# A recommender head in tiles of 128 rows: the hidden layers taken tile by tile, the first in fp32r parts, and the last two tiles stored in pieces

### What is the reference?

```python
users, items = interactions[:, 0], interactions[:, 1]          # 2048 pairs
x = concatenate([users_emb_w[users], items_emb_w[items]], 1)   # 2048 x 64
h = relu(x @ w1.T + b1)                                        # 64 -> 128
h = relu(h @ w2.T + b2)                                        # 128 -> 128
head_in = concatenate([one_hot(items, 1250), h], 1)            # 2048 x 1378
return sigmoid(head_in @ w_head.T + b_head)                    # 2048 x 1250
```

### What was edited?

- The hidden layers of all tiles are taken one tile at a time. The transpose of tile t + 2 stands on TensorE between the second and the last of the fp32r passes with hidden parts of tile t.
- VectorE splits each tile's embedding into a high part (rounded to fp32r) and the remainder, side by side in 128 columns. One transpose of 128 x 128 turns both, and the first layer becomes two fp32r matmuls over 128 rows, with the high and the low part of w1, each loaded twice, one below the other. VectorE makes those parts of w1 once.
- The bias passes of tiles 0 and 1 move ahead: the first between the transpose and the first layer of tile 0.
- ScalarE copies the hidden weights to PSUM as well, and VectorE's subtraction that makes their low part reads one operand from there.
- On ScalarE the two hidden layers of tile t + 1 come before the sigmoid of tile t - 1.
- Tile 14 is added, passed through the sigmoid and stored in two halves; of the three pieces of tile 15, ScalarE issues the last store itself.
- The bias is split on 10 partitions of 125 values instead of 125 partitions of 10.

```diff
--- before
+++ after
...
     LAST = TILES - 1
-    BP = 125
+    BP = 10
     BC = N // BP
     chunks = [(c, min(BANK, N - c)) for c in range(0, N, BANK)]
+    halves = [(0, N // 2), (N // 2, N - N // 2)]
     BANKS = len(chunks)
...
-
-    groups = [(0, 1), (1, 1)] + [(t, PAIR) for t in range(PAIR, TILES, PAIR)]
-    GROUPS = len(groups)
...
-        w1T_sb = sb("w1T_sb", [K1, H1], F32)
+        w1T_f = sb("w1T_f", [2 * K1, H1], F32)
+        w1T_hi = sb("w1T_hi", [2 * K1, H1], F32R)
+        w1T_lo = sb("w1T_lo", [2 * K1, H1], F32R)
...
-        embT = sb("embT", [K1, PAIR * P], F32)
-        h1T = sb("h1T", [H1, PAIR * P], F32)
-        h2T_f = sb("h2T_f", [H2, PAIR * P], F32)
...
+        emb = sb("emb", [P, 2 * K1], F32)
+        embT = sb("embT", [2 * K1, P], F32R)
+        h1T = sb("h1T", [H1, P], F32)
+        h2T_f = sb("h2T_f", [H2, P], F32)
...
@@ -127,20 +131,26 @@
         def _(sp):
             sp.dma_start(idx[:], pairs_v).then_inc(s_idx, 16)
             sp.dma_start(bias_f[:], bias_v).then_inc(s_bhead, 16)
-            sp.dma_start(w1T_sb[:], w1T).then_inc(s_w1, 16)
+            for half in range(2):
+                sp.dma_start(w1T_f[half * K1:(half + 1) * K1, :], w1T).then_inc(s_w1, 16)
...
             for r, part in enumerate((bias_hi, bias_lo)):
                 sp.dma_start(bias_parts[r:r + 1, :].bitcast(F32).rearrange("a (p c) -> a p c", p=BP),
                              part[:].bitcast(F32)).then_inc(s_bias_row, 16)
-            for t in range(LAST):
+            for t in range(LAST - 1):
                 sp.wait_ge(s_prob, t + 1)
                 sp.dma_start(out_v[:, t * N:(t + 1) * N], logits(t)).then_inc(s_out, 16)
-            for i, (c, n) in enumerate(chunks):
+
+            for i, (c, n) in enumerate(halves):
+                sp.wait_ge(s_half_prob, i + 1)
+                sp.dma_start(out_v[:, (LAST - 1) * N + c:(LAST - 1) * N + c + n],
+                             logits(LAST - 1, c, n)).then_inc(s_out, 16)
+            for i, (c, n) in enumerate(chunks[:-1]):
                 sp.wait_ge(s_last_prob, i + 1)
                 sp.dma_start(out_v[:, LAST * N + c:LAST * N + c + n], logits(LAST, c, n)).then_inc(s_out, 16)
-            sp.wait_ge(s_out, 16 * (LAST + BANKS))
+            sp.wait_ge(s_out, 16 * (LAST - 1 + len(halves) + BANKS))
 
...
             dve.wait_ge(s_bias_split, 1)
             nc.vector.tensor_tensor(bias_lo[:], bias_f[:], bias_hi[:].bitcast(F32),
                                     ALU.subtract).then_inc(s_bias_split, 1)
-            dve.wait_ge(s_hid_hi, 1)
-            nc.vector.tensor_tensor(w_hid_lo[:], w_hid_f[:], w_hid_hi[:].bitcast(F32),
-                                    ALU.subtract).then_inc(s_hid_lo, 1)
-
-            def copy_embT(g):
-                cols = groups[g][1] * P
-                dve.wait_ge(s_xT, g + 1)
-                nc.vector.tensor_copy(embT[:, 0:cols], ps_x[0:K1, 0:cols]).then_inc(s_embT, 1)
-
-            def split_h2(g):
-                cols = groups[g][1] * P
-                dve.wait_ge(s_h2, g + 1)
-                nc.vector.tensor_tensor(h2T_lo[g % SLOTS][:, 0:cols], h2T_f[:, 0:cols],
-                                        h2T_hi[g % SLOTS][:, 0:cols].bitcast(F32), ALU.subtract).then_inc(s_h2_lo, 1)
+            dve.wait_ge(s_w1, 32)
+            nc.vector.tensor_copy(w1T_hi[:], w1T_f[:]).then_inc(s_w1_parts, 1)
+            dve.wait_ge(s_w1_parts, 1)
+            nc.vector.tensor_tensor(w1T_lo[:], w1T_f[:], w1T_hi[:].bitcast(F32), ALU.subtract).then_inc(s_w1_parts, 1)
+
+            def split_hidden():
+
+                dve.wait_ge(s_hid_hi, 1)
+                dve.wait_ge(s_hid_f, 1)
+                nc.vector.tensor_tensor(w_hid_lo[:], acc[1][:, 0:N], w_hid_hi[:].bitcast(F32),
+                                        ALU.subtract).then_inc(s_hid_lo, 1)
+
+            def split_emb(t):
+                dve.wait_ge(s_rows[t], 32)
+                if t >= 1:
+
+                    dve.wait_ge(s_xT, t)
+                nc.vector.tensor_copy(emb[:, 0:K1].bitcast(F32R), embedding(t)).then_inc(s_emb_hi, 1)
+                dve.wait_ge(s_emb_hi, t + 1)
+                nc.vector.tensor_tensor(emb[:, K1:2 * K1], embedding(t), emb[:, 0:K1], ALU.subtract).then_inc(s_emb, 1)
+
+            def copy_embT(t):
+                dve.wait_ge(s_xT, t + 1)
+                nc.vector.tensor_copy(embT[:], ps_x[:, 0:P]).then_inc(s_embT, 1)
+
+            def split_h2(t):
+                dve.wait_ge(s_h2, t + 1)
+                nc.vector.tensor_tensor(h2T_lo[t % SLOTS][:], h2T_f[:], h2T_hi[t % SLOTS][:].bitcast(F32),
+                                        ALU.subtract).then_inc(s_h2_lo, 1)
 
             def add_rows(t):
                 dve.wait_ge(s_acc, t + 1)
                 nc.vector.tensor_tensor(logits(t), acc[t % SLOTS][:, 0:N], logits(t), ALU.add).then_inc(s_sum, 1)
 
+            split_emb(0)
             copy_embT(0)
+            split_hidden()
+            split_emb(1)
             copy_embT(1)
             split_h2(0)
+            split_emb(2)
+            copy_embT(2)
             split_h2(1)
-            add_rows(0)
-            copy_embT(2)
-            split_h2(2)
-            add_rows(1)
-            for g in range(2, GROUPS):
-                t = groups[g][0]
-                if t >= 3:
-                    add_rows(t - 1)
-                if g + 1 < GROUPS:
-                    copy_embT(g + 1)
-                add_rows(t)
-                if g + 1 < GROUPS:
-                    split_h2(g + 1)
+            for t in range(1, LAST):
+                add_rows(t - 1)
+                if t + 2 < TILES:
+                    split_emb(t + 2)
+                    copy_embT(t + 2)
+                split_h2(t + 1)
+            dve.wait_ge(s_acc, LAST)
+            for c, n in halves:
+                nc.vector.tensor_tensor(logits(LAST - 1, c, n), acc[(LAST - 1) % SLOTS][:, c:c + n],
+                                        logits(LAST - 1, c, n), ALU.add).then_inc(s_half_sum, 1)
             for i, (c, n) in enumerate(chunks):
                 dve.wait_ge(s_last_acc, i + 1)
                 nc.vector.tensor_tensor(logits(LAST, c, n), acc[LAST % SLOTS][:, c:c + n], logits(LAST, c, n),
@@ -228,21 +255,20 @@
             nc.scalar.activation(warm[:], warm[:], ACT.Sigmoid)
             act.wait_ge(s_hidden, 16)
             nc.scalar.activation(w_hid_hi[:], w_hid_f[:], ACT.Copy).then_inc(s_hid_hi, 1)
-
-            def relu_1(g):
-                cols = groups[g][1] * P
-                act.wait_ge(s_l1, g + 1)
-                nc.scalar.activation(h1T[:, 0:cols], ps_h[:, 0:cols], ACT.Relu, bias=b1_sb[:]).then_inc(s_h1, 1)
-
-            def relu_2(g):
-                cols = groups[g][1] * P
-                l2 = ps_h[:, PAIR * P:PAIR * P + cols]
-                act.wait_ge(s_l2, g + 1)
-                nc.scalar.activation(h2T_hi[g % SLOTS][:, 0:cols], l2, ACT.Relu, bias=b2_sb[:]).then_inc(s_h2_hi, 1)
-                if g >= 1:
-
-                    act.wait_ge(s_h2_lo, g)
-                nc.scalar.activation(h2T_f[:, 0:cols], l2, ACT.Relu, bias=b2_sb[:]).then_inc(s_h2, 1)
+            nc.scalar.activation(acc[1][:, 0:N], w_hid_f[:], ACT.Copy).then_inc(s_hid_f, 1)
+
+            def relu_1(t):
+                act.wait_ge(s_l1, t + 1)
+                nc.scalar.activation(h1T[:], ps_h[:, 0:P], ACT.Relu, bias=b1_sb[:]).then_inc(s_h1, 1)
+
+            def relu_2(t):
+                act.wait_ge(s_l2, t + 1)
+                nc.scalar.activation(h2T_hi[t % SLOTS][:], ps_h[:, P:2 * P], ACT.Relu,
+                                     bias=b2_sb[:]).then_inc(s_h2_hi, 1)
+                if t >= 1:
+
+                    act.wait_ge(s_h2_lo, t)
+                nc.scalar.activation(h2T_f[:], ps_h[:, P:2 * P], ACT.Relu, bias=b2_sb[:]).then_inc(s_h2, 1)
 
             def sigmoid(t):
                 act.wait_ge(s_sum, t + 1)
@@ -253,44 +279,39 @@
             relu_2(0)
             relu_1(1)
             relu_2(1)
-            sigmoid(0)
-            relu_1(2)
-            relu_2(2)
-            sigmoid(1)
-            for g in range(2, GROUPS):
-                t = groups[g][0]
-                if t >= 3:
-                    sigmoid(t - 1)
-                if g + 1 < GROUPS:
-                    relu_1(g + 1)
-                    relu_2(g + 1)
-                sigmoid(t)
+            for t in range(1, LAST):
+                relu_1(t + 1)
+                relu_2(t + 1)
+                sigmoid(t - 1)
+            for i, (c, n) in enumerate(halves):
+                act.wait_ge(s_half_sum, i + 1)
+                nc.scalar.activation(logits(LAST - 1, c, n), logits(LAST - 1, c, n),
+                                     ACT.Sigmoid).then_inc(s_half_prob, 1)
             for i, (c, n) in enumerate(chunks):
                 act.wait_ge(s_last_sum, i + 1)
                 nc.scalar.activation(logits(LAST, c, n), logits(LAST, c, n), ACT.Sigmoid).then_inc(s_last_prob, 1)
+            c, n = chunks[-1]
```

(155 more changed lines are left out.)

### Where does the old version spend its time?

How to read it: one execution, slowest core, us unless ns; L and a number is a source line. 1 busy time by engine, 2 the same in 40 slices (tenths; PEclk the granted TensorE clock), 3 DMA queues, 4 the chain that set the end, 5 groups by cost and what they waited for, 6 DMA issues and landing times.

```text
span 70.9 us, 712 instructions
## 1 busy us (share of the span) xinstructions
PE 59.0 (83%) x256; PEld 41.7 (59%) x256; DVE 33.5 (47%) x44; ACT 33.2 (47%) x48; POOL 31.6 (45%) x38
## 2 busy tenths in 40 slices
PE   1999975899979799999289969999999999997000
PEld 1444322787657488778075848588688868885000
DVE  3800810219109907563727273727555782859100
ACT  0706004331650855739242647274758457376700
POOL 3286886877868687786875656400000000000000
PEclk9999999999999999999999999999999999999995
DMA  0599988998998998999999999999994656268594
GB/s 1 62 342 316 258 246 272 248 266 319 261 385 238 287 365 271 417 390 418 422 414 418 420 417 417 422 416 418 415 415 178 269 212 251 87 274 336 226 376 146
DMA packets 6600, 21.81 MB, mean 308 GB/s; under 512 B 1670, under 2 KB 2246, under 8 KB 6598
## 3 DMA queue, kind: packets, MB, share of 16 engines
q0 software_dynamic: 2816, 10.77, 44.2%
q1 hardware_dynamic: 3350, 10.37, 37.1%
q10 hardware_dynamic: 432, 0.64, 3.0%
HBM read 11.53 MB, written 10.24 MB: 307 GB/s over the span
## 4 chain that ended last, share of the span: by engine, by line
POOL 31%; PE 29%; DMA 17%; issue 11%; ACT 3%; DVE 2%; ACTq 1%
PE acc L297 23%; POOL rows L157 17%; POOL rows L161 15%; DMA rows<-user_rows,idx 15%; DMA idx<-pairs 3%; PE ps_h L287 3%; PE ps_h L292 2%; DVE rows L196 2%; ACT rows L249 2%; ACT rows L270 1%; PE ps_x L278 1%; ACTq L48 1%
## 5 line engine op out<-in xcount | busy, mean ns | idle before, releaser
L196 DVE TENSOR_TENSOR rows<-acc,rows 128x1250 f32<-128x1250 f32 x15 | 21.9, 1458 | 9.0 <-PE acc L297 9.0
L249 ACT ACTIVATE rows<-rows 128x1250 f32<-128x1250 f32 x15 | 18.7, 1249 | 13.0 <-DVE rows L196 13.0
L157 POOL DMA_INDIRECT rows<-item_rows,idx x16 | 15.6, 977 | 7.8 <-issue 4.0
L161 POOL DMA_INDIRECT rows<-user_rows,idx x16 | 15.2, 953 | 4.9 <-issue 4.9
L297 PE MATMUL acc<-w_hid_hi,h2T_hi 128*128 128x512 f32 (+1 forms) x45 | 12.8, 391 | 0.0
L297 PE MATMUL acc<-bias_parts,bias_sel 128*128 128x512 f32 (+1 forms) x45 | 11.9, 372 | 0.0
L297 PE MATMUL acc<-w_hid_lo,h2T_hi 128*128 128x512 f32 (+1 forms) x45 | 11.2, 356 | 0.0
L297 PE MATMUL acc<-w_hid_hi,h2T_lo 128*128 128x512 f32 (+1 forms) x45 | 11.1, 354 | 0.0
L191 DVE TENSOR_TENSOR h2T_lo<-h2T_f,h2T_hi 128x256 fp32r<-128x256 f32 (+1 forms) x9 | 3.6, 396 | 13.7 <-ACT h2T_f L245 13.6
L333 PE MATMUL ps_x<-warm_pe 128*128 128x512 f32 x12 | 8.3, 867 | 1.5 <-DVE warm_pe L168 1.5
L297 PEld LDWEIGHTS acc<-bias_parts,bias_sel 128*128 128x128 f32 x45 | 7.3, 188 | 3.4 <-issue 2.3
(11 more groups left out here) (30 smaller groups left out, 25.4 us busy)
## 6 DMA issues: line engine op xcount, KB each, us to landing
probs<-rows SPq DMA_DIRECT2D x15, 625.0 KB, 5.9
w_hid_f<-w_hiddenT ACTq DMA_DIRECT2D x1, 625.0 KB, 4.3
probs<-rows SPq DMA_DIRECT2D x2, 256.0 KB, 3.3
rows<-item_rows,idx POOLq DMA_INDIRECT x16, 6.4
rows<-user_rows,idx POOLq DMA_INDIRECT x16, 6.8
probs<-rows SPq DMA_DIRECT2D x1, 113.0 KB, 2.9
w2T_sb<-w2T SPq DMA_DIRECT2D x1, 64.0 KB, 4.1
b_sb<-b ACTq DMA_DIRECT2D x2, 0.5 KB, 2.4
```

What stands on the lines that cost most here:

```text
L157: nc.gpsimd.indirect_dma_start(out=rows[:, at + UD:at + ROW], out_offset=None, in_=item_rows, in_offset=bass.IndirectOffsetOnAxis(ap=idx[: ...
L161: nc.gpsimd.indirect_dma_start(out=rows[:, at:at + UD], out_offset=None, in_=user_rows, in_offset=bass.IndirectOffsetOnAxis(ap=idx[:, 2 * ...
L196: nc.vector.tensor_tensor(logits(t), acc[t % SLOTS][:, 0:N], logits(t), ALU.add).then_inc(s_sum, 1)
L249: nc.scalar.activation(logits(t), logits(t), ACT.Sigmoid).then_inc(s_prob, 1)
```

### What were the times without the change?

| what | value |
|---|---|
| time, median of 3 runs | 72.76 us (72.53 to 73.06) |
| the profiled execution's own time | 72.85 us |
| its span in the profile | 70.9 us |
| PE (matmul) busy | 59.0 us, 83% |
| DVE / ACT busy | 33.5 us / 33.2 us |
| POOL (issue of the gathers) busy | 31.6 us |
| DMA moved | 21.81 MB, 308 GB/s over the span |
| granted TensorE clock, mean | 0.986 |

### What was expected?

To 42.6 us full DMA engines (417 GB/s) stall TensorE on gathered rows, then TensorE itself bounds the kernel. Gains of 1 (start), 1.9 (pace and lookahead) and 0.4 us (end) sum to 3.3 us: 69.4 us, range 67.3 to 71.0.

### What happened to the run time?

Run time went down by 5.2%.

The changed kernel took 69.04 us (median of 10 runs, 68.73 to 70.01), the kernel before 73.06 us beside it; the ratio is 0.9476 (95% interval 0.9424 to 0.9529), so about 3.8 us went. Its span is 68.3 us.

The account below looks back on a forecast made before the run.

Parts of the forecast that it names:

- the start: TensorE's start: with the bias pass ahead, the first high pass, at 13.93 us before, comes about 1 us sooner.
- TensorE's pace: TensorE's work per tile: fp32r first layer frees some 0.15 us, 3.07 to about 2.9 us; 1.9 us together with lookahead.
- the shorter reach for rows: TensorE's wait for gathered rows: two tiles ahead instead of three; alone over 3 us of stall, 1.9 us together with pace.
- the end: Sigmoid of tile 14, halved: ScalarE starts 0.7 us sooner but pays more fixed cost, 0.4 us gained.
- The DMA limit: Gathers and stores: 3.14 us a tile at 417 GB/s; sooner stores slow gathers, turning part of the gain into waits.
- The way to lose: Sigmoid, relu and VectorE steps loop, stalling TensorE 0.3 us a tile, ending at 74 us; slower by over 1%: chance 0.03.

### Why was the prediction right, and where its sum was not?

**The direction and the time.** The forecast was 69.4 us, from a sum of 1 us at the start, 1.9 us for TensorE's pace and the shorter reach for rows together, and 0.4 us at the end. The measured time is 69.04 us and the gain 3.8 us. The total is near, but the first two terms were mis-sized in opposite directions, so that it came this near is partly luck.

**The main cause.** The gain comes mainly from asking for gathered rows later. The old kernel stopped TensorE ahead of tile t until the rows of tile t + 3 had landed; the new one asks for tile t + 2, and only before the last pass of tile t. With that one old wait put back into the changed kernel and nothing else, it took 72.34 us (four runs, 70.54 to 74.34), beside 72.80 us for the kernel before, and each of its runs was slower than each of twelve executions of the changed kernel (68.61 to 70.08 us). Its run at a mean clock of 0.99 took 70.54 us. So the reach is worth about 1.5 us by that one run, and 3.3 us by the medians, which hold executions with a fallen clock: in the profiled one TensorE waited 2.32 us at one tile, and the granted clock then stood at 0.50 for over 2 us, as it had from 12 to 15 us. How far ahead the rows are wanted and how early in the tile came back together; no run parts them. I had counted 1.9 us for reach and pace together. That was too little: with 0.36 us for the start and 0.25 us for the end, as told below, some 3.2 us of the 3.8 us are left for the two (an estimate, by difference).

**The pace of TensorE.** I said that the first layer would cost 0.12 us a tile in two fp32r matmuls, that 0.15 us a tile would be freed, and the pace would be 2.9 us. The 0.15 us had no working behind it: 0.32 less 0.12 is 0.20. Measured were 0.18 us and 2.95 us, against 3.07 us before, so 0.12 us a tile was freed: right in kind, a little less than forecast. The first layer gave 0.14 us and the passes 0.06 us, and the second layer took 0.09 us back, as it costs 0.33 us a tile on 128 columns, where a pair took 0.49 us. With the first layer back in float32, still tile by tile, a tile took 3.23 us of TensorE, but the kernel only 69.70 us, 0.66 us more, with intervals that overlap. Most of the 4.2 us of work that the fp32r parts spare is hidden, in the waits for rows and behind a start that is over 1 us sooner without the split on VectorE.

**The DMA limit.** I said that after the change the DMA engines decide, at 417 GB/s, and that the sooner stores would slow the gathers. The trace shows it: 418 and 419 GB/s in the windows from 35 to 45 us, the median landing time of a gather of user rows 7.8 us after 6.8 us, and the rows of tile 11 landed at 43.6 us, after 42.6 us before (by 42.9 and at 43.3 us in the profiles of two variants with executions of 69.2 and 69.1 us). A transpose came every 3.41 us from tile 8 to tile 13; my estimate from bytes over rate was 3.14 us, and what makes up the rest was not looked into. With the second half of the columns of tiles 0 to 13 not stored, every wait for rows after 20 us went and the kernel took 65.33 us at full clock, 3.7 us less (65.86 us by the median of four); some 2.3 us of that are the waits. The Trainium skill, page "DMA: Bandwidth & Descriptors", section "Where 436 GB/s comes from", puts the ceiling of the 16 ports to SBUF at 435.2 GB/s. The trace is in accord: it stays at 401 to 424 GB/s for 27 us. The same section says that between HBM and SBUF HBM's share of about 358 GB/s is what binds; here, with reads and writes together, the measured 419 GB/s decides against it. The same page, section "Queues, rings and completion order", has each DMA engine take turns between the queues that have work, packet by packet; that gathers land later once stores come sooner agrees with it (6.8 and then 7.8 us).

**The start.** This is the step that failed. I counted the bias pass moved ahead as 1 us, because the first high pass would come 1 us sooner. It did, at 12.84 us after 13.93 us, and it was worth 0.36 us by the medians, which is within the noise: with the old order of the start put back, the kernel took 69.40 us (69.31 us in the execution profiled). In that profile the first high pass began at 14.79 us, TensorE then met no wait for rows, and the transpose of tile 15 came at 56.07 us. With the new start and only the old end put back, an execution of 69.16 us had 12.59 us and 55.57 us: of 2.2 us only 0.5 us was left. I had said in the same text that the DMA decides, and then added the start as if it did not: time won ahead of a stretch that waits for transfers is mostly waited away in it. Too much here and too little for the reach made the total come out, and that was luck.

**The end.** I counted 0.4 us for adding and storing tile 14 in halves. From its sum to the end of the span the kernel took 8.0 us before, 7.8 us after, and 8.05 us with the old end put back alone: 0.25 us. ScalarE did start 0.65 us sooner behind the start of the sum (0.85 us instead of 1.50 us), and its two halves took 1.45 us where the whole took 1.25 us. The times can't confirm it: with the old end the median of four runs was 70.23 us, and its two runs at a mean clock of 0.98 or more took 69.16 and 69.83 us.

**The way to lose.** I had feared a loop of sigmoid, relu and the new VectorE steps that stalls TensorE by 0.3 us a tile. Where rows had landed, tiles went by at 2.95 us without a wait; the two steps of the split take 0.21 and 0.23 us on average and fit in.

**The weights' split with an operand in PSUM** was in none of my terms. Reading the copy took 1.45 us (L198), where both operands in SBUF took 1.46 us; nothing is gained. It ended at 11.91 us, just ahead of the bias pass of tile 1, which needs it and started at 11.96 us, so it is not shown to be off the path. No run undid it alone, nor the new order on ScalarE, nor the bias on 10 partitions; what they are worth is not shown.

### What carries over to other kernels?

When gathers and stores share saturated DMA engines, look first at which tile's rows the compute engine waits for and how far ahead of their use that wait stands: here moving the wait to a later point gave between 1.5 and 3.3 us, and 4.2 us of work less on the engine gave 0.66 us. Do not add up terms ahead of and inside such a stretch; as long as waits are left in it, a sooner start or a shorter tile mostly lengthens them. What helps beyond that is fewer bytes in the stretch.

### What did the runs show of the hardware?

- TensorE's granted clock fell after short stretches of idling in some executions and not in others. In the changed kernel's profile, TensorE idled 0.97 us ahead of the first transpose and worked 0.39 us of the microsecond from 11 to 12 us; then:

```profile
11.00:12.00 1.00, 0.39 (x4) 0.32 (x3) 1.00 (x2) 0.37 (x1) 0.69 (x2) 1.00 0.96 383
12.00:13.00 1.00, 1.00 (x7) 0.87 (x6) 0.24 (x2) 0.63 (x2) 0.71 (x1) 0.74 1.00 167
13.00:14.00 1.00, 1.00 (x4) 0.81 (x4) 0.76 (x3) 0.00 (x0) 0.94 (x1) 0.50 0.91 349
```

  PEclk, the third number from the end, of 0.50 is 1.2 GHz, the lower of the two levels. A pass of three matmuls that shows 0.8 us elsewhere shows 1.39 us there. With 8 warm-up matmuls and no idling ahead of the first transpose, the clock stayed at 1.00, and the time did not change. The idling alone does not settle it: with the old order of the start TensorE idled 0.45 us there and the clock fell to 0.50 near 14.3 us, while the kernel before worked 0.46, 0.56 and 0.48 us of the microseconds from 10 to 13 us and its clock stayed at 1.00.
- The float32 first layer on 128 columns (one matmul, two records) costs TensorE 0.41 us in the chain, and the high pass behind it 0.77 us instead of 0.62 us; two fp32r matmuls of 128 columns on twice the rows cost 0.18 us. That is 0.38 us; 0.10 us of it comes back, as the float32 second layer took 0.23 us behind a float32 first layer and 0.33 us behind fp32r parts. Splitting the first layer into fp32r parts therefore freed 0.28 us a tile, at 0.44 us of VectorE work.
- A busy share of TensorE of 90 to 97% in a window can hide waits: in the stretch where a transpose came every 3.41 us instead of 2.95 us, the windows show 4.5 to 4.9 us busy out of 5. The distance from one tile's transpose to the next shows them whole.
